# Expert slots run block by block, results stored whole and gathered per token tile

### Which function is being tuned?

```python
h = embedding(x)                               # convolution over one-hot tokens
h = h + _L0_attn_ref(_layernorm(h), ...)       # linear recurrence
h = h + _L0_ffn_ref(_layernorm(h), ...)        # experts, hidden width 512
h = h + _L1_attn_ref(_layernorm(h), ...)       # softmax attention, 8 heads of 16
h = h + _L1_ffn_ref(_layernorm(h), ...)        # experts, hidden width 256

# both expert layers, in effect:
topv, topi = top_k(x @ router, 2)
w = softmax(topv)
y = sum over the 2 choices k of  w[k] * down[e](silu(gate[e](x)) * up[e](x)),  e = topi[k]
```

### What was edited?

The slots are ordered by block number first and by expert second: block 0 of every expert that has one, then block 1 of every expert, and so on. An expert's rows are filled in token order, so a chunk's last row is known; a table (`due`) holds, for each chunk, after how many groups of four slots all its rows are done. 39 slots are run instead of 40; surplus slots go to spare blocks. SyncE stores each slot's result whole, in the place of its block, and GpSimd gathers the results straight into SBUF, one indirect DMA per tile and choice, when the chunk is due. Layer 0 gathers chunks 0 to 3 after the weight splits, and chunks 4 to 7 inside the attention loop. One token buffer serves both layers, and the other buffer that is cleared is now the result buffer.

```diff
-SLOTS = 2 * NT * P // SW + E
-ROW = 2 * P + 4
+BL = CAP // SW
+SPARE = E - 1
+SLOTS = 2 * NT * P // SW + E - 1
+ROW = 2 * P
...
-            clear(0)
-            clear(1)
+            clear(xbuf, blank.bitcast(BF16), s_zero[0])
+            clear(ybuf, blank, s_zero[1])
...
+                def store(n, slot):
+                    after(sp, f_ye, first + n + 1)
+                    at = sp.value_load(btab[0:1, ds(n, 1)], min_val=0, max_val=E * BL + SPARE - 1)
+                    sp.dma_start(yt[ds(at, 1)].rearrange("q p a f -> (q p) a f"), ysb[:, slot, :, :]
+                                 ).then_inc(f_st[slot], 16)
+
+                def turn(n, slot, more=True):
+                    if more:
+                        after(sp, f_T, first + n + 1)
+                        load(n + 4, slot)
+                    if not isinstance(n, int) or n > 1:
+                        store(n - 2, (slot - 2) % 4)
...
-            def results(layer):
-
-                t0 = layer * SLOTS
-                if not layer:
-                    pool.wait_ge(s_whi, 2)
-                    pool.wait_ge(s_wlo, 2)
-                    stage(0)
-                    stage(1)
-                for n in range(SLOTS):
-                    if not layer and n < 24:
-                        split_piece(n)
-                    after(pool, f_id, t0 + n + 1)
-                    after(pool, f_ye, t0 + n + 1)
-                    for a in range(2):
-                        pool.indirect_dma_start(ybuf, bass.IndirectOffsetOnAxis(ap=dest[:, n, a:a + 1], axis=0),
-                                                ysb[:, n % 4, a, :], None, bounds_check=2 * CAP - 1, oob_is_err=False
-                                                ).then_inc(f_st[n % 4], 16)
+            def fetch(layer, c):
+
+                if c == 0:
+                    pool.wait_ge(s_due, layer + 1)
+                if layer or c < NC // 2:
+                    done = pool.value_load(due[0:1, layer, c:c + 1], min_val=16, max_val=320)
+                    for j in range(4):
+                        pool.wait_ge(f_st[j], done)
+                    apart(pool)
+                for k in range(2):
+                    for j in range(CH):
+                        t = c * CH + j
+                        y = Y[:, c, k, j, :] if layer or c >= NC // 2 else Y0[:, c, k, j, :]
+                        pool.indirect_dma_start(y, None, ybuf, bass.IndirectOffsetOnAxis(ap=pos[:, t, k:k + 1], axis=0)
+                                                ).then_inc(s_gath[c], 16)
...
-            results(0)
+            pool.wait_ge(s_whi, 2)
+            pool.wait_ge(s_wlo, 2)
+            stage(0)
+            stage(1)
+            for n in range(24):
+                split_piece(n)
+            pool.wait_ge(s_scat, 32 * NT)
+            for c in range(NC // 2):
+                fetch(0, c)
...
+                if i < NC // 2:
+                    fetch(0, i + NC // 2)
...
-            results(1)
+            for c in range(NC):
+                fetch(1, c)
...
+            def tables(layer):
+
+                after(dve, s_qp, NC * (layer + 1))
+                full = [P, BL, E]
+                link(dve.tensor_tensor(by_block(present), cnt[:, NC:NC + 1, :].to_broadcast(full), by_block(limit),
+                                       ALU.is_gt))
+                link(dve.tensor_tensor_scan(rank, ONES, present, 0.0, ALU.mult, ALU.add))
+                places_of_blocks(layer)
+                due_slots(layer)
+                dve.wait_ge(s_line, layer + 1)
+                dve.tensor_copy(btab[:, 0:SLOTS], bank[5][0:1, 256:256 + SLOTS])
+                link(dve.tensor_copy(etab[:, 2:2 + SLOTS], bank[5][0:1, 384:384 + SLOTS]))
+                dve.sem_inc(s_tabs, 1)
+
+            def due_slots(layer):
+
+                one_ = [1, NC, BL * E]
+                at_c = cnt[0:1, 1:NC + 1, :].unsqueeze(2).to_broadcast([1, NC, BL, E])
+                link(dve.tensor_tensor(seen[0:1, :, :].rearrange("p c (j e) -> p c j e", e=E), at_c,
+                                       by_block(limit[0:1, :]).unsqueeze(1).to_broadcast([1, NC, BL, E]), ALU.is_gt))
+                link(dve.tensor_tensor(seen[0:1, :, :], seen[0:1, :, :], rank[0:1, :].unsqueeze(1).to_broadcast(one_),
+                                       ALU.mult))
+                link(dve.tensor_reduce(last_slot[:, :], seen[0:1, :, :], AX, ALU.max))
+                link(dve.tensor_tensor(fours[:, :, :], last_slot[:, :].unsqueeze(2).to_broadcast([1, NC, 10]),
+                                       step4[:, :].unsqueeze(1).to_broadcast([1, NC, 10]), ALU.is_gt))
+                link(dve.tensor_reduce(last_slot[:, :], fours[:, :, :], AX, ALU.add))
+                link(dve.tensor_scalar(due[:, layer, :], last_slot[:, :], 16.0, 160.0 * layer, ALU.mult, ALU.add))
+                dve.sem_inc(s_due, 1)
...
             def combine(c, i):
 
-                after(dve, s_g, NC + c + 1)
+                layer = c // NC
+                dve.wait_ge(s_gath[i], 64 + 128 * (layer + 1))
                 for k in range(2):
                     for j in range(CH):
...
+                        y = Y[:, i, k, j, :] if layer or i >= NC // 2 else Y0[:, i, k, j, :]
+                        row = h[:, i * CH + j, :]
...
-            with dve.Fori(0, NC) as i:
+            for i in range(NC):
                 combine(NC + i, i)
                 dve.sem_inc(s_fin, 1)
```

More of the change, by code:

```diff
@@ L55 @@
 SCALES_B = newton_scales(1e-9, STEPS_B)
-AT = E + NT + SLOTS
-CN = AT + P + 2 * NT
-NOWHERE = 1 << 20
+AT = E + NT
+CN = AT + P + 2
 (LS, DW, DRE, DIM, LRE, LIM, MBR, MBI, PBR, PBI) = range(10)
@@ L141, in build @@
         cn = sb("cn", [P, CN])
[L142 to L143 removed]
+        io8, jfill, TRI = cn[:, 0:E], cn[:, E:E + NT], cn[:, AT:AT + P]
+        here, spare = cn[:, AT + P:AT + P + 1], cn[:, AT + P + 1:AT + P + 2]
         Wr = sb("Wr", [P, 2, E])
@@ L153, in build @@
         posf = later(2 * CH, F32, "p (t k) -> p t k", k=2)
[L154 to L164, removed]
+        present = later(BL * E)
+        rank = later(BL * E)
+        within = later(BL * E)
+        seen = later(NC * BL * E, F32, "p (c n) -> p c n", c=NC)
+        limit = sb("limit", [P, BL * E])
+        cnt = sb("cnt", [P, NC + 1, E])
+        spot = sb("spot", [P, 8])
+        last_slot = sb("last_slot", [1, NC])
+        fours = sb("fours", [1, NC, 10])
+        due = sb("due", [1, 2, NC], I32)
+        step4 = sb("step4", [1, 10])
         mk = sb("mk", [P, CH, E], BF16)
@@ L202, in build @@
         ysb = part(at_ + 4608, 1024, ("p (s a n) -> p s a n", dict(s=4, a=2)))
-        dest = part(at_ + 5632, 2 * SLOTS, ("p (n a) -> p n a", dict(a=2)), I32)
-        xbufs = [nc.dram_tensor(f"xbuf{layer}", [E * CAP, ROW], BF16).ap() for layer in range(2)]
-        ybuf = nc.dram_tensor("ybuf", [2 * CAP, P], F32).ap()
+        xbuf = nc.dram_tensor("xbuf", [E * CAP + SPARE * SW, ROW], BF16).ap()
+        ybuf = nc.dram_tensor("ybuf", [E * CAP + SPARE * SW, P], F32).ap()
         wv_sb = later(P)
@@ L248, in build @@
         s_tabs, s_trb, s_pl, s_qp = (sem(n) for n in ("s_tabs", "s_trb", "s_pl", "s_qp"))
-        s_res = [sem(f"s_res{c}") for c in range(4)]
         s_stg1 = [sem("s_stg1a"), sem("s_stg1b")]
-        s_wh1, s_wl1, f_id = sem("s_wh1"), sem("s_wl1"), sem("f_id")
+        s_wh1, s_wl1, s_spot, s_line, s_due = (sem(n) for n in ("s_wh1", "s_wl1", "s_spot", "s_line", "s_due"))
         s_g, s_st, s_rs, s_nb, s_dw, s_zd = (sem(n) for n in ("s_g", "s_st", "s_rs", "s_nb", "s_dw", "s_zd"))
@@ L273, in build @@
             "s_state", "s_w2", "s_d21", "s_e21", "s_mk", "s_cnt", "s_pos"))
-        s_zero = [sem("s_zero0"), sem("s_zero1")]
-        s_scat = [sem(f"s_scat{k}") for k in range(3)]
+        s_zero = [sem("s_zerox"), sem("s_zeroy")]
+        s_scat = sem("s_scat")
         s_stg = [sem("s_stg0"), sem("s_stg1")]
@@ L363, in _, with clear @@
             sp.dma_start(rows_sb[:, :, :], rows).then_inc(s_wat, 16)
-            def clear(layer):
-                z = blank.bitcast(BF16)
-                rows_ = xbufs[layer].rearrange("(p a) c -> p (a c)", p=P)
+            def clear(buf, z, done):
+                rows_ = buf.rearrange("(p a) c -> p (a c)", p=P)
                 sp.dma_start(rows_.rearrange("p (b n) -> p b n", n=z.shape[-1]),
-                             z.unsqueeze(1).to_broadcast([P, E * CAP * ROW // P // z.shape[-1], z.shape[-1]])
-                             ).then_inc(s_zero[layer], 16)
+                             z.unsqueeze(1).to_broadcast([P, rows_.shape[-1] // z.shape[-1], z.shape[-1]])
+                             ).then_inc(done, 16)
             for c in range(NC):
@@ L376, in _ @@
             sp.dma_start(stages[2], w0[:, 2, :]).then_inc(s_stg[0], 16)
-            clear(0)
-            clear(1)
+            clear(xbuf, blank.bitcast(BF16), s_zero[0])
+            clear(ybuf, blank, s_zero[1])
             def ffn_sync(layer):
                 first = layer * SLOTS
```

(143 more changed lines are left out.)

59 lines of the change are left out of this document (16 added, 43 removed).

### Where does the old version spend its time?

The page is one execution under the profiler, slowest core; times in us unless marked ns, Lnnn a source line. Parts: engine busy times, 40 slices in busy tenths (PEclk is TensorE's granted clock), DMA queues, the critical chain, the costliest instruction groups (busy, mean ns, idle before and its releaser), DMA issues.

```text
span 927.1 us, 19920 instructions
## 1 busy us (share of the span) xinstructions
PE 654.8 (71%) x5788; PEld 487.8 (53%) x5789; DVE 589.0 (64%) x1584; ACT 393.0 (42%) x764; POOL 497.6 (54%) x712
## 2 busy tenths in 40 slices
PE   3979777676405999999934787878878824998700
PEld 2768454344204888888922444454545414887600
DVE  3478699779743767776753667766566443776516
ACT  1345434224402555555523555565555421555500
POOL 6789580266781777764441214453534452777740
PEclk9989997776557999999976788788797756999955
DMA  6599999211314231211133211212120002333235
GB/s 210 152 342 295 310 306 327 82 35 47 136 43 138 65 99 53 60 53 53 36 129 110 80 58 44 72 47 69 58 69 24 25 29 70 91 101 97 63 99 183
DMA packets 63289, 101.07 MB, mean 109 GB/s; under 512 B 10330, under 2 KB 43870, under 8 KB 62464
## 3 DMA queue, kind: packets, MB, share of 16 engines
q1 hardware_dynamic: 50784, 73.40, 25.6%
q0 software_dynamic: 11696, 26.32, 8.9%
q10 hardware_dynamic: 752, 0.66, 0.2%
HBM read 77.19 MB, written 59.31 MB: 147 GB/s over the span
## 4 chain that ended last, share of the span: by engine, by line
PE 46%; DVE 17%; POOL 14%; issue 12%; ACT 5%; DMA 4%; SPq 1%; DVEq 1%; ACTq 0%; POOLq 0%
PE PS L1483 34%; PE PS L1712 8%; POOL xbuf L619 5%; POOL region L468 3%; DVE early L1397 3%; POOL ybuf L656 2%; DVE h L1308 2%; PE PS L1681 2%; ACT xn L941 2%; DVE work L1158 2%; PE PS L1523 2%; DMA ybuf<-work 1%; ACT work L914 1%; DVE work L1148 1%; DVE work L1151 1%
## 5 line engine op out<-in xcount | busy, mean ns | idle before, releaser
L656 POOL DMA_INDIRECT ybuf<-work x160 | 171.6, 1073 | 113.0 <-ACT work L882 69.6
L619 POOL DMA_INDIRECT xbuf<-xrow,pos x128 | 137.1, 1071 | 145.6 <-DVE pos L1219 94.0
L1483 PE MATMUL PS<-work,region 128*128 128x256 bf16 (+1 forms) x1472 | 163.8, 345 | 0.0
L869 ACT ACTIVATE work<-PS 128x512 f32<-128x512 f32 x120 | 71.6, 597 | 157.9 <-PE PS L1483 157.9
L1283 DVE TENSOR_TENSOR work<-work,PS 128x512 f32<-128x512 f32 x120 | 82.5, 687 | 69.6 <-PE PS L1483 60.1
L1483 PEld LDWEIGHTS PS<-work,region 128*128 (+1 forms) x1472 | 108.1, 109 | 30.6 <-issue 12.5
L1397 DVE TENSOR_REDUCE early<-PS 128x4 f32<-128x1024 f32 x64 | 78.1, 1222 | 68.6 <-PE PS L1483 60.8
L1712 PE MATMUL PS<-region,work 128*128 x1440 | 100.1, 219 | 5.3 <-ACT work L882 4.4
L1712 PEld LDWEIGHTS PS<-region,work 128*128 128x128 bf16 x1440 | 88.2, 98 | 12.0 <-issue 8.5
L1288 DVE TENSOR_TENSOR work<-work 128x512 bf16<-128x512 f32 x120 | 87.5, 729 | 1.3 <-ACT work L873 1.2
L1483 PE MATMUL PS<-early 128*128 128x256 f32 x280 | 76.3, 406 | 7.9 <-DVE early L1069 4.7
(11 more groups left out here) (324 smaller groups left out, 1200.2 us busy)
## 6 DMA issues: line engine op xcount, KB each, us to landing
xbuf<-blank SPq DMA_DIRECT2D x2, 16640.0 KB, 92.8
early<-xbuf SPq DMA_DIRECT2D x80, 130.0 KB
region<-ybuf SPq DMA_DIRECT2D x32, 256.0 KB, 4.8
region<-stack_dram SPq DMA_DIRECT2D x90, 64.0 KB
region<-w SPq DMA_DIRECT2D x2, 2048.0 KB, 12.4
stack_dram<-HL SPq DMA_DIRECT2D x15, 256.0 KB, 2.1
region<-w POOLq DMA_DIRECT2D x3, 1024.0 KB, 5.6
ybuf<-work POOLq DMA_INDIRECT x160
```

Source lines behind the costliest of these rows:

```text
L619: pool.indirect_dma_start(flat, bass.IndirectOffsetOnAxis(ap=pos[:, t, k:k + 1], axis=0), xra[:, t, 2 * k:2 * k + SENT], None).then_inc(s_ ...
L656: pool.indirect_dma_start(ybuf, bass.IndirectOffsetOnAxis(ap=dest[:, n, a:a + 1], axis=0), ysb[:, n % 4, a, :], None, bounds_check=2 * CAP ...
L869: act.activation(sg[:, j % 2, :], bank[2 * (j % 2)], ACT.Silu).then_inc(f_sg, 1)
L1483: return pe.matmul(o, lhsT, rhs, start=first, stop=last)
```

### How fast was the old version?

| what | value |
|---|---|
| median of 3 runs | 932.06 us |
| profiled execution, its own time | 928.91 us |
| its span in the profile | 927.1 us |
| TensorE (PE) busy | 654.8 us, 71% |
| VectorE (DVE) busy | 589.0 us, 64% |
| GpSimd (POOL) busy | 497.6 us, 54% |
| ScalarE (ACT) busy | 393.0 us, 42% |
| granted TensorE clock, mean | 0.829 |
| results scattered by GpSimd (line 656) | 160 transfers, 171.6 us |
| tokens dispatched by GpSimd (line 619) | 128 transfers, 137.1 us |

### Did it help?

Faster: a run takes 1.1% less time than it did.

| | before | after |
|---|---|---|
| median of 16 runs | 933.07 us | 921.74 us (919.08 to 929.48) |
| ratio | | 0.9891, 95% interval 0.9871 to 0.9911 |
| span of the profiled execution | 927.1 us | 920.1 us |
| TensorE / VectorE busy | 654.8 / 589.0 us | 651.8 / 572.6 us |
| GpSimd busy | 497.6 us | 453.4 us |

A forecast was written before the change was run, and what follows sets the result against it. Both expert stages keep TensorE nearly full, but late scatters, read-back and additions set their ends. Saving 15 us at the first end and 22 at the second gave 932 - 15 - 22 = 895 us, range 882 to 910.

The forecast's parts named there:

- the earlier end of the first stage: First expert stage's end: the 11.7 us gap before VectorE's additions shrinks to almost nothing; with one slot less, 15 us.
- The guess of the slots: Second expert stage's end: two or three chunks fall due with slots 32 to 36, near 865 to 872.
- 2.48 us a slot: Second expert stage: slots keep the earlier kernel's pace, so slot 38 starts near 787.1 + 34 x 2.48 = 871.
- where GpSimd has room: Attention: the first layer's other chunks' gathers fall there, where GpSimd has room; no cost was given.
- the price of VectorE's additions: Second expert stage's end: VectorE, free at about 875, needs 8 x 2.4 us, to about 895.
- the longer tables: Block tables: their extra length hides behind the last dispatch.
- The strongest way to slower: Very uneven routing makes nearly all chunks due with both layers' last slots: about 955 us; slower overall had chance 0.04.

### Why was the prediction wrong?

The change was forecast at 895 us (882 to 910) and took 921.7, 11 us less than the kernel before instead of 37. The direction held; three terms failed. The forecast gave its times of the second expert stage on the clock of the kernel before and took 15 us off afterwards, for the earlier end of the first stage. With these off, it had VectorE free for the additions at 860 us and the end at 890; the profile has 877.1 and 920.1. Of the 30 us between, 13 lie behind VectorE's last expert operation, 10 in the attention and 7 in the pace of the second stage's slots. (By the medians the miss is 27 us; the profiled execution of the kernel before lay 4 us under its median.)

**Main cause: in the second expert layer the last gathers come too late.** The forecast had two or three chunks falling due with slots 32 to 36, and put that 5.5 to 8.5 us after the start of those slots, so that three chunks' gathers would begin about 6 us before VectorE is free (24 gathers of 1.29 us, ending near 900 on the clock of the kernel before). The guess of the slots holds as far as it can be seen: the sixth chunk waits for slots 32 to 35. What was too small is the time from a slot to its stored result. Slot 35's first expert multiplication starts at 866.2, its store is issued at 876.5, and the chunk is due near 879: 13 us. The sixth chunk's gathers start at 880.8, 3.7 us after VectorE is free, and at 1.25 us each the last 24 gathers end at 910.7. Landing, addition and output then take 9.4 us, where 5 were forecast. GpSimd had idled 62 us (38.4 + 11.8 + 11.9) before the first three chunks, and VectorE waits for each of the last three. With half of the layer's gathers left out the kernel took 908.7 us. With the wait for due chunks left out, on top of stores that need no table entry, all 64 gathers ended 22 us before the stage did and the kernel took 897.1 us, for 914.6 with the wait: about 15 us by the ratios to the kernel before. The forecast had itself counted 10 us of such waiting (905 for the end, 895 by VectorE's additions alone). By the code, a chunk is due when the last block that it wrote to is done in any expert, counted in groups of four slots, and the later blocks, which only the fuller experts have, run last; how many rows each expert got was not read out.

**The slots of the second stage did not keep their pace.** The forecast carried over 2.48 us a slot from the kernel before. SyncE had only loads to issue there; now it has a load and a store for each slot, and each of the two takes an entry from the block table. The trace shows them every 1.27 us, 2.54 us a slot, and twice in four slots a step of 1.6 to 1.9 us, where a store waits for its result and the next load stands behind it. Once in four slots a transposition waits for its load, and slots 4 and 8 are 2.69 us a slot apart. With stores to fixed places, without the table entry, the slots were back at 2.48 us and the kernel took 914.6 us, 9 us less by the ratios. The sum missed this because it had no term for the stores on SyncE's queue. The Trainium skill, "DMA: Bandwidth & Descriptors", section "Issuing engines are not separate DMA queues", says that the issuing engine's time to start a transfer is usually small beside the transfer. For the bare issue the trace agrees, 0.35 us of queue for a store that lands after 1.7 us; with the table entry each step takes 1.27 us.

**The attention gave back two thirds of the first gain.** That the first stage's end shrinks by 15 us was right: the additions started 15.1 us earlier. But the forecast sent the other 32 gathers into the attention, "where GpSimd has room", and gave them no cost. The second stage began only 5.4 us earlier. The gathers come in bursts of 10 us, and each burst stood in GpSimd's queue ahead of the norm scales for the chunk three ahead. The first of the four bursts cost nothing. At the other three the scales were wanted before the burst was over: in the kernel before they start 6.9, 1.8 and 1.6 us after the start of the bias addition that stands ahead of them; with the change they start at 590.17 us, for example, right behind the last gather of 589.16. The Trainium skill, "PSUM — Partial Sum Buffer", section "Engine vs sequencer instructions", states that GpSimd's queue is strictly first in, first out; the trace agrees, with these two starts. With nothing changed but the scales put first, the lead stayed at 15.1 us over the bursts and the kernel took 914.9 us, 7.8 us less by the ratios.

The scales put first and the stores without a table entry together took 906.1 us, 14.8 us less than the change, so these two losses add up within the intervals. With the 15 us of the due waits the three make about 30 us; some 890 us would be the time without any of them, an estimate, as all three together were not run.

Right were also the price of VectorE's additions (2.3 us a chunk for 2.4) and the longer tables: their last step, at 762.4 us, lies before the last dispatched rows have landed, at 767.2. The strongest way to slower, nearly all chunks due with the last slots in both layers, did not come: in the first layer chunks 0 to 3 were gathered by 428 us, well before the stage's end, and in the second five of the eight chunks were gathered by 880.5.

### What carries over to other kernels?

An in-order engine with idle time still has no room in front of an instruction that another engine needs at once: look at what stands behind a burst in its queue, and put the urgent instruction first (worth 7.8 us here). When transfers move from one engine to another, count their issue time, table reads included, on the new queue against the time of one slot. Overlapping a consumer with a producer by chunks is worth what the last chunks' due times allow: read how many chunks become due only near the end, add the time from a slot's start to its stored result (13 us here), and price their work behind it.

### What was not expected of the hardware?

One chunk of the attention ran slower with the change, and in four of the five other runs: between the norm scales of attended chunks 4 and 5, 28.1 us for 24.5 before (25.5 in the run without the wait for due chunks). The windows of these stretches, in the kernel before, after the change, and with the scales first (stretch, us, busy time and count by engine, granted TensorE clock, DMA share, GB/s):

```profile
676.22:700.71 24.49, 18.69 (x212) 12.00 (x206) 15.79 (x45) 13.16 (x21) 11.66 (x18) 0.93 0.19 60
```

```profile
668.59:696.72 28.13, 23.44 (x212) 14.15 (x206) 15.88 (x45) 13.12 (x21) 11.61 (x17) 0.76 0.16 52
```

```profile
661.05:689.18 28.13, 23.44 (x212) 14.18 (x206) 15.88 (x45) 13.12 (x21) 11.61 (x18) 0.76 0.17 52
```

The same 212 matmuls take 23.44 us at a mean granted clock of 0.76 and 18.69 at 0.93, while VectorE's, ScalarE's and GpSimd's busy times are the same. So the 3.6 us go with the clock. The chunk before it goes the other way: between the scales of attended chunks 3 and 4 the kernel before takes 30.9 us at a mean clock of 0.78, the change 28.8 at 0.88, and the run without the wait for due chunks 33.6 at 0.70. Over both chunks the change loses 1.5 us. Why the lower clock falls on one chunk or the other stays open; no run was made for it.
